# Ternary weight codes in a VectorE pass and a ScalarE pass, with a ring of six weight blocks

## The diff under test

ScalarE's rounding pass (scale, add the magic number) moves to VectorE, in place in the block and at the place itself. VectorE's two passes (subtract the magic number with a cap at 1; cap at -1 into fp8) go away; ScalarE makes the code in their stead, as the sign of the rounded value minus the magic number, two places later, straight from the block into the fp8 tile. The two bf16 tiles between the passes are replaced by a sixth weight block; a block is free once its code is made. The order of the calls within the slots stays.

```diff
--- before.py
+++ after.py
@@ -124,12 +124,11 @@
     s_x1v = sem("x1_normed")
     s_x1s = [sem("x1_stored0"), sem("x1_stored1")]
 
-    s_wl = [sem("w_block_ld%d" % i) for i in range(5)]
+    s_wl = [sem("w_block_ld%d" % i) for i in range(6)]
     s_wab = sem("abs_sum")
     s_wrs = sem("abs_rowsum")
     s_wsc = sem("w_scale")
     s_wrd = sem("w_rounded")
-    s_wmn = sem("w_capped")
     s_w8 = sem("w_codes")
     s_w8s = [sem("codes_stored%d" % i) for i in range(3)]
     s_w8l = [sem("gate_codes"), sem("up_codes"), sem("down_codes")]
@@ -159,6 +158,7 @@
     identB = sbt("identB", [128, 128], BF16)
     srep = sbt("srep", [128, 8], F32)
     mgc = sbt("mgc", [128, 1], F32)
+    ngc = sbt("ngc", [128, 1], F32)
     mhalf = sbt("mhalf", [128, 1], F32)
 
 
@@ -242,8 +242,7 @@
     lnv1 = sA("lnv1", [128, 10], F32)
     ones = sA("ones", [128, 128], F32)
     sgs = sA("sgs", [128, 100], F32)
-    wblk = [sA("wblk%d" % i, [128, 1024], F32) for i in range(5)]
-    wcap = [sA("wcap%d" % i, [128, 1024], BF16) for i in range(2)]
+    wblk = [sA("wblk%d" % i, [128, 1024], F32) for i in range(6)]
     w8o = [sA("w8o%d" % i, [128, 1024], F8) for i in range(3)]
     esA.close()
 
@@ -420,15 +419,15 @@
         if kind == "abs":
             e.wait_ge(s_wab, n + 1)
         else:
-            e.wait_ge(s_wmn, n + 1)
+            e.wait_ge(s_w8, n + 1)
 
     def sync_load(e, k):
         if not 0 <= k < len(WLIST):
             return
-        if k >= 5:
-            wait_block_free(e, k - 5)
+        if k >= 6:
+            wait_block_free(e, k - 6)
         m, r = divmod(WLIST[k][1], 32)
-        e.dma_start(out=wblk[k % 5][:], in_=w3_d[m, :, r * 1024:(r + 1) * 1024]).then_inc(s_wl[k % 5], 16)
+        e.dma_start(out=wblk[k % 6][:], in_=w3_d[m, :, r * 1024:(r + 1) * 1024]).then_inc(s_wl[k % 6], 16)
 
     def sync_w(e, t, i):
         k = place(t, i)
@@ -530,6 +529,7 @@
         e.memset(negh[:], -0.5)
         e.memset(mhalf[:], -0.5)
         e.memset(mgc[:], MAGIC)
+        e.memset(ngc[:], -MAGIC)
         e.memset(ones[:], 1.0)
         e.memset(Sf[:], 0.0)
         e.drain()
@@ -1126,18 +1126,12 @@
             e.tensor_scalar(out=w, in0=w, scalar1=nwcol[:, 0:1], scalar2=None, op0=ALU.mult).then_inc(s_wov, 1)
 
     def v_cap(e, t, i):
-        for k, n in blocks(t, i, 2, ("tern",)):
-            e.wait_ge(s_wmn, n + 1)
-            if n >= 3:
-                e.wait_ge(s_w8s[n % 3], 16 * (n // 3))
-            e.tensor_scalar(out=w8o[n % 3][:], in0=wcap[n % 2][:], scalar1=-1.0, scalar2=None, op0=ALU.max,
-                            saturate=False).then_inc(s_w8, 1)
-        for k, n in blocks(t, i, 1, ("tern",)):
-            e.wait_ge(s_wrd, n + 1)
-            if n >= 2:
-                e.wait_ge(s_w8, n - 1)
-            e.tensor_scalar(out=wcap[n % 2][:], in0=wblk[k % 5][:], scalar1=-MAGIC, scalar2=1.0, op0=ALU.add,
-                            op1=ALU.min).then_inc(s_wmn, 1)
+        for k, n in blocks(t, i, 0, ("tern",)):
+            m = n // 32
+            e.wait_ge(s_wl[k % 6], 16 * (k // 6 + 1))
+            e.wait_ge(s_wsc, m + 1)
+            e.tensor_scalar(out=wblk[k % 6][:], in0=wblk[k % 6][:], scalar1=srep[:, 4 + m:5 + m], scalar2=MAGIC,
+                            op0=ALU.mult, op1=ALU.add).then_inc(s_wrd, 1)
 
     def v_rowsum(e, t):
         for m in tot_at(t):
@@ -1451,16 +1445,16 @@
         e.activation(out=negexpA[:], in_=negexpA[:], func=AF.Exp).then_inc(s_nega, 1)
 
     def a_w(e, t, i):
-        for k, n in blocks(t, i, 0, ("abs", "tern")):
-            e.wait_ge(s_wl[k % 5], 16 * (k // 5 + 1))
-            w = wblk[k % 5]
-            if WLIST[k][0] == "abs":
-                e.activation(out=w[:], in_=w[:], func=AF.Abs, accum_out=sgs[:, n:n + 1]).then_inc(s_wab, 1)
-            else:
-                m = n // 32
-                e.wait_ge(s_wsc, m + 1)
-                e.activation(out=w[:], in_=w[:], func=AF.Identity, scale=srep[:, 4 + m:5 + m],
-                             bias=mgc[:, 0:1]).then_inc(s_wrd, 1)
+        for k, n in blocks(t, i, 0, ("abs",)):
+            e.wait_ge(s_wl[k % 6], 16 * (k // 6 + 1))
+            w = wblk[k % 6]
+            e.activation(out=w[:], in_=w[:], func=AF.Abs, accum_out=sgs[:, n:n + 1]).then_inc(s_wab, 1)
+        for k, n in blocks(t, i, 2, ("tern",)):
+            e.wait_ge(s_wrd, n + 1)
+            if n >= 3:
+                e.wait_ge(s_w8s[n % 3], 16 * (n // 3))
+            e.activation(out=w8o[n % 3][:], in_=wblk[k % 6][:], func=AF.Sign, bias=ngc[:, 0:1],
+                             saturate=False).then_inc(s_w8, 1)
 
     def a_round(e, t, k, w):
         if not has_tile(t):
```

## The computation

```
def _weight_quant(w):
    scale = 1.0 / jnp.clip(jnp.mean(jnp.abs(w)), 1e-05)
    wq = jnp.clip(jnp.round(w * scale), -1.0, 1.0) / scale
...
x = _layernorm(x + _L0_attn_ref(x, ...), axis=-1)
x = _layernorm(x + _L0_ffn_ref(x, L0_ffn_w_gate, L0_ffn_w_up, L0_ffn_w_down), axis=-1)
```

## Baseline

| what | value |
|---|---|
| time of the profiled execution | 2911.88 us |
| its span, slowest core | 2910.3 us |
| PE / DVE / ACT / POOL busy in the span | 89% / 60% / 48% / 26% |
| stretch 850 to 1150 us: PE / DVE / ACT busy | 254.15 / 235.22 / 202.41 us |
| stretch 1150 to 1300 us: PE / DVE / ACT busy | 127.00 / 120.41 / 98.13 us |
| ScalarE magnitude pass (L1458), 128x1024 f32, x96 | 1050 ns each |
| VectorE cap pass (L1139), 128x1024 bf16 from f32, x96 | 774 ns each |
| ScalarE table load (ACT_TABLE_LOAD) | 1283 ns each |

### Profiler output for the unedited kernel

The page is one execution under the profiler, slowest core; times in us unless marked ns, Lnnn a source line. Parts: engine busy times, 40 slices in busy tenths (PEclk is TensorE's granted clock), DMA queues, the critical chain, the costliest instruction groups (busy, mean ns, idle before and its releaser), DMA issues.

```text
span 2910.3 us, 79607 instructions; the slowest of 8 cores (2894.8 to 2910.3 us)
## 1 busy us (share of the span) xinstructions
PE 2590.0 (89%) x30793; PEld 1532.4 (53%) x30918; DVE 1753.4 (60%) x3058; ACT 1397.6 (48%) x1893; POOL 759.7 (26%) x726
## 2 busy tenths in 40 slices
PE   5888888888888888886549999999999999999998
PEld 4566666665666566564324444444444444444444
DVE  2576777777777778777735455455455455455453
ACT  3667666666666667565214333333333333333332
POOL 2445564554555465454200000000000000000000
PEclk9899999999999999998669999999999999999999
DMA  9343334334433334433520000000000000000000
GB/s 188 97 118 114 107 126 135 122 114 126 126 112 125 129 112 134 132 102 114 193 101 15 23 22 30 23 23 30 23 22 30 23 23 30 23 22 30 23 23 22
DMA packets 108732, 224.43 MB, mean 77 GB/s; under 512 B 48976, under 2 KB 61392, under 8 KB 107728
## 3 DMA queue, kind: packets, MB, share of 16 engines
q1 hardware_dynamic: 104480, 203.53, 20.8%
q0 software_dynamic: 3888, 15.80, 3.2%
HBM read 180.54 MB, written 46.14 MB: 78 GB/s over the span
## 4 chain that ended last, share of the span: by engine, by line
PE 73%; DVE 7%; issue 7%; SPq 6%; DMA 3%; POOL 2%; ACT 1%; DVEq 0%; POOLq 0%; ACTq 0%
PE Fp L1056 15%; PE Fp L1076 15%; PE Fp L1063 15%; SPq L477 6%; PE Gp L721 5%; PE Gp L864 4%; PE Fp L899 4%; PE Gp L751 3%; PE Gp L738 2%; PE Gp L793 2%; PE Gp L1044 2%; PE Fp L907 2%; DMA hnfm<-hn 2%; DVE x1t L1263 1%; POOL rsm L645 1%
## 5 line engine op out<-in xcount | busy, mean ns | idle before, releaser
L1056 PE MATMUL Fp<-wg,xqfm 128*128 128x512 fp8e4 x2048 | 485.5, 380 | 1.3 <-ACT xqfm L1635 1.3
L1063 PE MATMUL Fp<-wu,xqfm 128*128 128x512 fp8e4 x2048 | 484.7, 380 | 0.0
L1076 PE MATMUL Fp<-wd,hqfm 128*128 128x512 fp8e4 x2048 | 447.2, 379 | 0.0
L1650 ACT ACTIVATE sil<-Fp,xsc 128x512 f32<-128x512 f32 x256 | 176.1, 688 | 562.1 <-PE Fp L1056 562.0
L1380 DVE SCALAR_TENSOR_TENSOR h<-Fp,xsc,sil 128x512 f32<-128x512 f32 x256 | 192.0, 750 | 371.5 <-PE Fp L1063 368.7
L702 POOL TENSOR_TENSOR lnv<-lnv,mhalf 128x1 f32<-128x1 f32 x32 | 17.6, 549 | 1404.0 <-DVE lnv L1420 1404.0
L1063 PEld LDWEIGHTS Fp<-wu,xqfm 128*128 128x128 bf16 x2048 | 200.7, 98 | 242.6 <-issue 1.6
L1076 PEld LDWEIGHTS Fp<-wd,hqfm 128*128 128x128 bf16 x2048 | 200.3, 98 | 241.4
L1056 PEld LDWEIGHTS Fp<-wg,xqfm 128*128 128x128 bf16 x2048 | 194.1, 98 | 207.3 <-issue 3.2
L721 PE MATMUL Gp<-xfm,wqkvT 128*128 128x256 bf16 x2048 | 248.8, 275 | 39.0 <-ACT qkvs L1493 24.3
L721 PEld LDWEIGHTS Gp<-xfm,wqkvT 128*128 128x128 bf16 x2048 | 192.2, 98 | 68.5 <-issue 42.2
(11 more groups left out here) (182 smaller groups left out, 4350.5 us busy)
## 6 DMA issues: line engine op xcount, KB each, us to landing
wblk<-w SPq DMA_DIRECT2D x192, 512.0 KB, 5.5
x1t<-x SPq DMA_DIRECT2D x32, 512.0 KB, 4.7
x1s<-x1t SPq DMA_DIRECT2D x32, 512.0 KB, 2.9
x1g<-x1s SPq DMA_DIRECT2D x32, 512.0 KB, 3.2
out<-ot SPq DMA_DIRECT2D x32, 512.0 KB, 2.6
w8s<-w8o SPq DMA_DIRECT2D x96, 128.0 KB, 4.3
xfm<-xT POOLq DMA_DIRECT2D x15, 512.0 KB, 6.7
hnfm<-hn SPq DMA_TRANSPOSE x256
```

Of the source, the lines that this page charges most:

```text
L1056: r = e.matmul(psg, lhsT=xqfm[:, xb + ic * 128: xb + (ic + 1) * 128], rhs=wg8[:, ic * INNER + cc * 512: ic * INNER + (cc + 1) * 512], star ...
L1063: r = e.matmul(psu, lhsT=xqfm[:, xb + ic * 128: xb + (ic + 1) * 128], rhs=wu8[:, ic * INNER + cc * 512: ic * INNER + (cc + 1) * 512], star ...
L1076: r = e.matmul(psolA if oc == 0 else psolB, lhsT=hqfm[:, kk * 128:(kk + 1) * 128], rhs=wd8[:, kk * 1024 + oc * 512: kk * 1024 + (oc + 1) * ...
L1650: e.activation(out=sil[:, (cc % 2) * 512:(cc % 2) * 512 + 512], in_=psg, func=AF.Silu, scale=xsc[:, 4 + 2 * (t % 2):5 + 2 * (t % 2)]).then ...
```

## Timing with the edit

The edit saved 1.2% of the run time.

The kernel after takes 2883.43 us (median of 4 runs, 2878.78 to 2885.65), the kernel before 2918.2 us. The ratio is 0.9883, with a 95% interval of 0.9862 to 0.9904: 34 us less by the ratio, 35 us by the medians. Ratios leave out the executions in which the cores of one die ran markedly longer at a lower granted clock, as that of 3063.32 us of the kernel before.

A forecast was written before the change was run, and what follows sets the result against it. TensorE was taken to pace phase 1, about 85% busy, with gaps at hand-overs. Counting 20 us of 34 us from freed transposes and perhaps 5 us from VectorE's hand-overs, it predicted 2894 us, range 2868 to 2922 us.

The forecast's parts named there:

- Direction and path: Phase 1: transposes of `hn` no longer wait behind SyncE's store and VectorE passes; faster, 2894 us, within 2% at 85%.
- The size of the largest gap: Phase 1, output projection waiting for DMA transposes of `hn`: 67.7 us over 32 tiles, 2.1 us each.
- The gain from letting the transposes go: SyncE's queue in slots with codes: 20 us in 18 slots plus 14 us in 8, sum 34 us, 20 counted.
- the discount: Phase 1: of 34 us freed at the transposes not all reaches the end; 20 us counted.
- the next gap: TensorE's waits on VectorE, then state updates: closes behind the transposes' gap, so only 20 of 34 us count.
- The split between the stages: Codes alternating with magnitudes: 18 slots at 1.1 us, 20 us; the 8 slots after: 1.8 us each, 14 us.
- VectorE's relief: VectorE, off the transposes' path: two passes become one, some 70 us over 96 blocks; perhaps 5 us through shorter hand-overs.
- ScalarE, 1.23 us to about 1.05 us: ScalarE's pass per code: 1.23 us traded for about 1.05 us, 18 us in all.
- The way to the other side: ScalarE's sign function outside loaded tables: up to two 1.28 us loads per code, 3035 us; slower by over 2%: 7%.

## Looking back

### Why the prediction was right, and where its sizes were off

**The cause.** The kernel became 34 us faster (ratio 0.9883) mainly because the eight DMA transposes of `hn` no longer stand in SyncE's queue behind VectorE passes. With SyncE held again behind the VectorE pass that follows `hn`, at the point where the kernel before was held, and nothing else changed, the kernel after lost 26 us (ratio 0.9973, 0.9958 to 0.9988, in place of 0.9883). The second cause is one VectorE pass of about 0.7 us less per code: an extra pass of 0.67 us on the kernel after cost 9 us by the medians and 14 us by the ratios (0.9932, 0.9906 to 0.9958). Both put back gave 1.0032 (0.9999 to 1.0066), the time of the kernel before or a little more.

**Direction and path: right.** The prediction said that SyncE's store behind `hn` waits for VectorE and holds up the transposes, and that the change lets them go. The delay from the end of `hn` to its first transpose fell from 1.26 to 0.48 us per tile while codes alternate with magnitudes, and from 2.60 to 0.22 us after that.

**The size of the largest gap was misread.** The prediction took TensorE's 67.7 us of waiting for the transposes as 2.1 us in each of 32 tiles, while codes are made. On the same core 27.9 us of it are one wait behind the last tile, which the change left nearly as it was (26.4 us). While codes were made the waits came to 39.1 us, and after the change to 20.2 us. The forecast's sum did not use the 2.1 us; it went by the lengths of the passes and of the store's issue.

**The gain from letting the transposes go, 34 us in the sum, of which 20 were counted: the discount was too large.** Holding them back again cost 26 us (19 to 34 us by the intervals). The forecast assumed that the next gap (VectorE, then state updates) closes behind the first. Where codes alternate it did not: TensorE's wait for the transposes fell by 6.8 us on core 4 while the waits for the state update `Sb` stayed at 11.3 us (11.5 before). Where codes stand alone it did in part: the wait for the transposes fell by 12.1 us (18.7 to 6.6 us), the one for `Sb` rose by 2.6 us (5.5 to 8.1 us) and one for VectorE's `NY` by 3.8 us (2.4 to 6.2 us).

**A part of that gain goes through TensorE's clock, which the forecast did not have.** The mean granted clock over the executions in the ratios was 0.964 before and 0.967 after, 0.967 with the extra pass alone and 0.963 with the queue held back alone; that is about 212, 191, 191 and 214 us of the kernel at the lower level, 1.2 GHz. A 128x512 matmul took 379 ns at the upper level and 631 ns at the lower, a 64x64 one 193 and 238 ns. From these numbers, an estimate: the 23 us more at the lower level with the queue held back cost 4 to 9 us of the 26, if TensorE worked all through them. Where codes alternate, TensorE waited 20.1 us for the transposes with the queue held back and 13.6 us without (core 4), and was at the lower level for 40 and 27 us. That the later transposes bring the lower clock is what the runs suggest, since it went with the queue held back and not with the extra pass; no run shows the clock's share by itself.

**The split between the stages was off, and its errors cancelled.** The forecast had 1.1 us for each of 18 slots and 1.8 us for each of 8, so 20 us ahead of tile 23 and 14 us behind. The trace has 11.0 us ahead of tile 23 and 19.1 us from there to tile 31. That the two add up to nearly the same is luck. In the alternation the delay fell by 0.8 us, not 1.1 us, because after the change the first transpose still starts 0.4 to 1.1 us late in every other tile. In the stage with codes alone it fell by 2.4 us, not 1.8 us, because the two passes, the block load and the code store all stood ahead. The gain there is of both causes together: on the kernel after, from tile 23 to 31, the queue held back cost 8 us, the extra pass 5 us, and the two at once 21 us.

A move of the transposes alone, on the kernel before, gave 9.4 us of the 11.0 ahead of tile 23 (704.2 us from tile 6 to 23 in place of 713.6) and nothing after it, since the load and the store that it put behind the transposes then came late: VectorE waited 20.2 us for code stores. That the sixth block counts there, with codes that ScalarE makes, is an argument and not shown: a block is then free without VectorE's work behind `hn`, and SyncE's wait for a free block fell from 90.0 us before to 18.8 us after (core 4, 1105 to 1430 us). How much of the gain is the block's alone was not run.

**VectorE's relief, 5 us: too small by 4 to 9 us.** The forecast saw the passes that the change took from VectorE as off the path, but for shorter hand-overs. After the change the remaining pass is on it twice in a slot with codes alone (in the chain that ended last, ahead of the state update `Sb` and of `OW`), and where codes alternate one of the two old passes stood right ahead of `OW`, on which the next tile's matmuls wait: 8.4 us of waiting before, 2.4 us after, 8.8 us with an extra pass put there.

**ScalarE, 1.23 us to about 1.05 us: the pass took 1.14 us.** The three ScalarE passes over 128x1024 took 1.05 us without a per-partition operand (magnitudes), 1.14 us with one (the code's bias) and 1.23 us with two (the rounding's scale and bias). The forecast took the magnitude pass as its model. The Trainium skill, "ScalarE: Activation LUTs", section "What ACT_TABLE_LOAD costs", gives 186 ns + 0.833 ns per element of a partition's row and about 93 ns more for each pointer operand. By that rule 1.04, 1.13 and 1.23 us are the estimates for the three passes, and the trace agrees within 0.02 us. No wait of TensorE for a code pass shows in either trace, so the miss moved nothing that can be seen.

**The way to the other side did not come.** The prediction's risk was that the sign function needs table loads on ScalarE, up to two per code. The loads are the same in both traces, line by line (47, 16, 16, 16 and three single ones, 1283 ns each): the sign function needed none. What came as a new wait is another thing: ScalarE waited 37.9 us for code stores ahead of its code pass, since three fp8 tiles take turns. Whether more tiles would give something was not tried.

**What stays open.** The price of the queue held back (0.0090) and that of the extra pass, measured behind it (0.0059), sum to 0.0149, 43 us; the gain is 0.0117, 34 us. So the rest of the change may cost up to 9 us, though the interval of the run with both put back (0.9999 to 1.0066) just takes in a cost of nothing, and one of its executions, 28 us above the next, makes up 4 of the 9 us. By stage that run equals the kernel before where codes stand alone (350.6 to 348.8 us) and lost against it from tile 6 to 23 (720.6 to 713.6 us), with a delay of the transposes of 1.31 us in place of 1.26 us and 40 us at TensorE's lower clock in place of 29 us. What does it was not isolated.

### What to carry to other kernels

SyncE's instructions here stand in one fixed order, and a transfer inherits every wait of those ahead of it: eight transposes behind one or two VectorE passes of 0.7 us cost 26 us of 2918 us. If a transfer on the critical path stands behind a store whose data come from a busy engine's off-path work, read the delay from the producer's end to the transfer's first issue, tile by tile. Take the wait away by having the store's data ready earlier, from another engine, with a buffer more; reordering the issues alone can move the lateness to what was pushed back. And an off-path pass is off the path only at its place: one just ahead of the work that the next tile starts from costs time, the same pass elsewhere may not.

### What the runs showed that was not expected

- The price of a late transfer is large in this pipeline. On the kernel with the extra pass, delays of 2.05 us per tile in place of 0.42 us (tiles 6 to 22) and 2.71 us in place of 0.25 us (from tile 23) made 42 us by the medians (37 us by the ratios): of 17 x 1.63 + 8 x 2.46 = 47 us of delay, most was paid. On the kernel before it was less: 17 x 1.12 = 19 us of delay taken away gave 9.4 us.
- Making transfers late on SyncE went with a lower granted clock on TensorE: the kernel after spent 191 us at 1.2 GHz, with the queue held back 214 us, with an extra VectorE pass alone 191 us.
- Where the block load stands relative to one wait matters. SyncE was made to wait for the VectorE pass behind `hn`. With the block load of that place ahead of the wait, where codes alternate, the kernel ran at 0.9973 (0.9958 to 0.9988), with the load behind it at 1.0001 (0.9990 to 1.0011). That is 8 us, for transposes that left 0.64 us later in each of 17 tiles (1.95 in place of 1.31 us).
